# An AdaLN transformer block: a second fp32 bias product on TensorE in each group of key tiles, a later low half, and a rearranged start and end of the feed-forward part

## The diff under test

TensorE adds the bias of the last head in the second and the fourth key tile of each group instead of the fourth alone. VectorE makes the low half of queries and keys after the third score tile of a step instead of before its second bias addition. Around the start of the feed-forward part, ScalarE runs a SiLU of one column before its last evacuation of attention, and TensorE issues the first tile's gate and up products in three pieces, the first two ahead of the last `weigh`. At the end, the last two tiles are transposed into two banks at once, both ahead of the down products of these tiles, the last down product goes to a bank of its own, and VectorE orders its last steps otherwise.

```diff
@@ -329,12 +330,12 @@
         OUTER = (0, HG - 1)
 
         def bias_on_pe(u, o):
-            return o == 1 and u % QT == QT - 1
+            return o == 1 and u % QT in (1, 3)
 
         def biases_on_dve(b, u, o):
             if o == 0:
                 return b * UNITS + u + 1
-            return b * (QT - 1) * NG + (QT - 1) * (u // QT) + min(u % QT + 1, QT - 1)
+            return b * 2 * NG + 2 * (u // QT) + (1, 1, 2, 2)[u % QT]
...
@@ -1154,6 +1155,8 @@
                     f_xlift(F_LIFT[u])
                 if u in F_XT:
                     f_evac_xT(F_XT[u], F_XT[u] % 2)
+            act.wait_ge(svec_made, 4)
+            nc.scalar.activation(warm[:, :], svec[:, :], ACT.Silu).then_inc(silu_warm, 1)
             evac_out(B - 1, NG - 1)
 
 
@@ -1191,14 +1194,22 @@
                 nc.scalar.activation(f_hz, f_hn, ACT.Abs, scale=MAGIC).then_inc(f["hz"], 1)
                 if inside(2):
                     f_evac_xT(t + 2, j % 2)
-                if inside(-1):
+                if inside(-1) and inside(1):
                     f_evac_hT(t - 1, (j - 1) % 2, 0)
+
+            whole = PS[:, 1:3, :].rearrange("p b n -> p (b n)")[:, 0:KD * P].rearrange("p (c n) -> p c n", n=P)
+
+            def f_evac_last(t, s):
+                act.wait_ge(f["hT"], 2 * t + 2)
+                act.wait_ge(f["dn"], t - 1)
+                nc.scalar.activation(f_hT[:, s, 0:3, :], whole[:, 0:3, :], ACT.Copy).then_inc(f["hTe"], 1)
+                nc.scalar.activation(f_hT[:, s, 3:5, :], whole[:, 3:5, :], ACT.Copy)
+                nc.scalar.activation(f_hT[0:64, s, 5, :], whole[0:64, 5, :], ACT.Copy).then_inc(f["hTe"], 1)
 
             f_silu(0)
             steps(act, act_step)
-            f_evac_hT(TILES - 2, (TILES - 2) % 2, 1)
-            f_evac_hT(TILES - 1, (TILES - 1) % 2, 0)
-            f_evac_hT(TILES - 1, (TILES - 1) % 2, 1)
+            f_evac_last(TILES - 2, (TILES - 2) % 2)
+            f_evac_last(TILES - 1, (TILES - 1) % 2)
...
@@ -1437,8 +1448,6 @@
                 for what, k, g, idx in uses(b, u - 1, last) if u > 2 else ():
                     if what == "o":
                         divide(k, g, idx)
-                    if what == "p":
-                        qk_low(k, g)
                 if not bias_on_pe(v, 1):
                     add_bias(nb, v, 1)
                 if late(nb, v):
@@ -1446,6 +1455,9 @@
                 if prep and u in (5, 16):
                     aggregate(2 * (b + 2) + (u == 16))
                 maxima(kb, kg, tiles[2:3])
+                for what, k, g, idx in uses(b, u - 1, last) if u > 2 else ():
+                    if what == "p":
+                        qk_low(k, g)
                 if prep:
                     if u in (3, 4):
...
@@ -1576,7 +1588,7 @@
                 wait(dve, f["hn"], t - 1)
                 nc.vector.scalar_tensor_tensor(out=f_hb[:, j % 2], in0=up, scalar=1.0 / (WLIFT * XLIFT), in1=f_sa, op0=ALU.mult,
                                                op1=ALU.mult).then_inc(f["hb"], 1)
-                if inside(-3):
+                if inside(-3) and two:
                     f_residual(*tile_at(i, j, -3), t - 3, t + 3 if three else TILES)
                 hq.largest(t, f_hb[:, j % 2])
                 if two:
@@ -1585,9 +1597,14 @@
                 hq.scales(t, j % 2)
                 if two:
                     xq.take(t + 2)
+                if not two:
+                    hq.inverse(t)
                 if before:
                     hq.add(t - 1)
-                hq.inverse(t)
+                if two:
+                    hq.inverse(t)
+                else:
+                    f_residual(*tile_at(i, j, -3), t - 3)
                 if three:
                     f_centre(tile_at(i, j, 3)[0], t + 3, (j + 3) % QT, own_x)
                 if before:
@@ -1605,11 +1622,11 @@
                     xq.inverse(t + 3)
 
             steps(dve, dve_step)
+            hq.add(TILES - 1)
+            hq.take(TILES - 1)
             f_residual(B - 1, 1, TILES - 3)
-            for op in (hq.add, hq.take):
-                op(TILES - 1)
-            for t in (TILES - 2, TILES - 1):
-                f_residual(B - 1, t % QT, t)
+            f_residual(B - 1, 2, TILES - 2)
+            f_residual(B - 1, 3, TILES - 1, bank=0)
...
@@ -1880,13 +1897,16 @@
                 if u in F_XT:
                     pe.wait_ge(max_done, N_S * NG * B)
                     f_transpose_x(F_XT[u])
+                if u == UNITS - 2:
+                    f_gate_up(0, 0, (0,))
+
+
+            pe.wait_ge(biased_late, 2 * LEAD)
+            f_gate_up(0, 0, (S,))
             weigh(B - 1, UNITS - 1)
-
-
             for o in range(2):
                 pe.wait_ge(biased_outer[o], biases_on_dve(B - 1, UNITS - 1, o))
-            pe.wait_ge(biased_late, 2 * LEAD)
-            f_gate_up(0, 0)
+            f_gate_up(0, 0, (2 * S,))
             outputs_T(B - 1, NG - 1, misc(B - 1, "o3", True))
             for o in range(2):
                 pe.wait_ge(exp_outer[o], UNITS * B)
@@ -1905,13 +1925,25 @@
                     last = nc.tensor.transpose(pb[0:rows, k, :], f_hq[:, P * kc:P * kc + rows], ident[:, :])
                 last.then_inc(f["hT"], 1)
 
-            def f_down(t, s, chunks=range(KD)):
+            whole = PS[:, 1:3, :].rearrange("p b n -> p (b n)")[:, 0:KD * P].rearrange("p (c n) -> p c n", n=P)
+
+            def f_transpose_last(t, evacuated):
+                pe.wait_ge(f["hq"], t + 1)
+                pe.wait_ge(f["hb"], TILES)
+                pe.wait_ge(f["hTe"], evacuated)
+                for kc in range(KD):
+                    rows = min(P, INNER - P * kc)
+                    last = nc.tensor.transpose(whole[0:rows, kc, :], f_hq[:, P * kc:P * kc + rows], ident[:, :])
+                last.then_inc(f["hT"], 2)
+
+            def f_down(t, s, chunks=range(KD), bank=5):
                 if 0 in chunks:
                     pe.wait_ge(f["hTe"], 2 * t + 2)
-                    wait(pe, f["yg"], t)
+                    if bank == 5:
+                        wait(pe, f["yg"], t)
                 for kc in chunks:
                     rows = min(P, INNER - P * kc)
-                    last = nc.tensor.matmul(PS[:, 5, 0:D], f_hT[0:rows, s, kc, :], WDN[0:rows, kc, :], start=(kc == 0),
+                    last = nc.tensor.matmul(PS[:, bank, 0:D], f_hT[0:rows, s, kc, :], WDN[0:rows, kc, :], start=(kc == 0),
                                             stop=(kc == KD - 1))
                 if KD - 1 in chunks:
                     last.then_inc(f["dn"], 1)
@@ -1930,15 +1962,14 @@
                     f_transpose_x(t + 2)
                 if inside(-2):
                     f_down(t - 2, j % 2, range(4, KD))
-                if inside(-1):
+                if inside(-1) and inside(1):
                     f_transpose_h(t - 1, 0)
 
             steps(pe, pe_step)
-            f_transpose_h(TILES - 2, 1)
+            f_transpose_last(TILES - 2, 2 * (TILES - 2))
+            f_transpose_last(TILES - 1, 2 * (TILES - 1))
             f_down(TILES - 2, (TILES - 2) % 2)
-            f_transpose_h(TILES - 1, 0)
-            f_transpose_h(TILES - 1, 1)
-            f_down(TILES - 1, (TILES - 1) % 2)
+            f_down(TILES - 1, (TILES - 1) % 2, bank=0)
 
```

More of the change, by code:

```diff
@@ L133, in adaln_block @@
         svec = sb("svec", [P, 1])
+        warm = sb("warm", [P, 1])
         svec_down = sb("svec_down", [P, 1])
@@ L279, in adaln_block @@
             "st_middle", "st_copied", "biased_pool", "biased_late"))
-        exp_pool = sem("exp_pool")
+        exp_pool, silu_warm = sem("exp_pool"), sem("silu_warm")
         pv_done, ot_done = sem("pv_done"), sem("ot_done")
@@ L1558, in _, with f_residual @@
             xq = Chain("x", own_xs, f_xns, own_xs, f_xin, f_xn, f_xz, own_x, f_xr)
-            def f_residual(i, j, t, shifted=TILES):
+            def f_residual(i, j, t, shifted=TILES, bank=5):
                 dve.wait_ge(f["dn"], t + 1)
@@ L1565, in f_residual @@
                 wait(dve, f["out"], t)
-                nc.vector.tensor_tensor(own_x, PS[:, 5, 0:D], f_gb, ALU.mult).then_inc(f["yg"], 1)
+                nc.vector.tensor_tensor(own_x, PS[:, bank, 0:D], f_gb, ALU.mult).then_inc(f["yg"], 1)
                 dve.wait_ge(f["yg"], t + 1)
```

## The program it belongs to

```python
# x: (8, 512, 256), 16 heads of 16; the feed-forward part has 704 inner columns
h = layernorm(x) * (1 + ca) + sa                # sa .. gb: six rows of silu(c) @ wmod
x = x + ga * attention(h)
h = layernorm(x) * (1 + cb) + sb
x = x + gb * ffn(h)

def attention(x):
    pos_k, pos_q = heads(pe @ w_pos.T)
    tok_k, tok_q, tok_v = heads((layernorm(x) * gamma + beta) @ w_tok.T)
    attn = (tok_q @ tok_k.T + pos_q @ pos_k.T) / scale
    attn = attn + bias_table[k - q + 256]       # one value per head and distance
    return softmax(attn) @ tok_v

def ffn(x):                                     # fp4_linear: both operands rounded to
    gate, y = fp4_linear(x, w_gate), fp4_linear(x, w_up)   # FP4 in blocks of 16
    return fp4_linear(silu(gate) * y, w_down)
```

## Baseline

| | |
|---|---|
| time, median of 3 runs | 932.71 us (927.57 to 933.65) |
| the profiled execution: its time, its span | 933.03 us, 931.2 us |
| TensorE busy | 799.3 us (86%) |
| VectorE busy | 830.6 us (89%) |
| ScalarE busy | 644.7 us (69%) |
| GpSimd busy | 641.4 us (69%) |
| chain that ended last | PE 41%, ACT 22%, issue 12%, DVE 11% |

### Profiler output for the unedited kernel

How to read it: one execution, slowest core, us unless ns; L and a number is a source line. 1 busy time by engine, 2 the same in 40 slices (tenths; PEclk the granted TensorE clock), 3 DMA queues, 4 the chain that set the end, 5 groups by cost and what they waited for, 6 DMA issues and landing times.

```text
span 931.2 us, 15460 instructions
## 1 busy us (share of the span) xinstructions
PE 799.3 (86%) x4020; PEld 343.8 (37%) x4020; DVE 830.6 (89%) x2162; ACT 644.7 (69%) x1255; POOL 641.4 (69%) x685
## 2 busy tenths in 40 slices
PE   3545898898899989989989989987679999999996
PEld 1222222332332323323323323322236666666664
DVE  3799899999989989989989989998689999999983
ACT  3341698998998898898898898876535545444441
POOL 2357676986986887887788887672356666666662
PEclk9876899999999999999999999998999999999999
DMA  9886212122122122132132122120021112220310
GB/s 303 287 263 185 63 36 81 57 86 80 59 86 81 52 92 70 49 105 69 35 106 72 47 66 76 49 86 13 6 75 58 58 57 86 67 75 31 92 40 23
DMA packets 58263, 77.32 MB, mean 83 GB/s; under 512 B 8168, under 2 KB 48752, under 8 KB 58176
## 3 DMA queue, kind: packets, MB, share of 16 engines
q1 hardware_dynamic: 52096, 63.61, 22.1%
q10 hardware_dynamic: 6080, 12.73, 3.9%
HBM read 58.08 MB, written 17.97 MB: 82 GB/s over the span
## 4 chain that ended last, share of the span: by engine, by line
PE 41%; ACT 22%; issue 12%; DVE 11%; POOL 1%; DMA 1%; ACTq 1%; SPq 1%; DVEq 0%; POOLq 0%
PE PS L1873 12%; PE PS L1914 9%; ACT PT L1060 8%; PE PS L1795 5%; PE PS L1741 4%; DVE PS L1370 4%; PE PS L1778 3%; PE PS L1905 3%; ACT PM L1060 3%; ACT PT L1068 2%; DVE PT L1396 2%; ACT Xn L1074 2%; PE PS L1777 2%; ACT QHL L970 2%; DVE mx L1370 1%
## 5 line engine op out<-in xcount | busy, mean ns | idle before, releaser
L1370 DVE CUSTOM_DVE_ANT_0 PS<-PS,arena 128x512 f32<-128x512 f32 x512 | 342.8, 708 | 4.7 <-PE PS L1741 3.7
L1741 PE MATMUL PS<-KS,QS 112*128 112x512 f16 x512 | 200.1, 397 | 50.5 <-DVE mx L1370 34.4
L1060 ACT ACTIVATE PT<-PT 128x512 f32<-128x512 f32 (+1 forms) x288 | 207.6, 724 | 34.5 <-DVE PT L1396 20.9
L1778 PE MATMUL PS<-QS,KS 114*128 114x512 f16 x512 | 166.9, 388 | 21.2 <-ACT PM L1068 11.1
L708 POOL TENSOR_TENSOR PT<-PT,arena 128x512 f32<-128x512 f32 x120 | 151.5, 1272 | 35.7 <-ACT PT L1068 35.2
L1396 DVE TENSOR_TENSOR PT<-PS,arena 128x512 f32<-128x512 f32 x224 | 153.0, 685 | 12.9 <-PE PS L1778 12.2
L708 POOL TENSOR_TENSOR PM<-PM,arena 128x512 f32<-128x512 f32 x120 | 150.4, 1269 | 16.0 <-ACT PM L1068 15.7
L1795 PE MATMUL PS<-PT,Vc 128*32 128x512 f32 x768 | 141.3, 623 | 12.3 <-ACT PM L1060 5.4
L1741 PEld LDWEIGHTS PS<-KS,QS 112*128 112x128 f16 x512 | 49.9, 98 | 221.6 <-DVE mx L1370 117.5
L1873 PE MATMUL PS<-WGU,Vn 128*128 128x512 f16 (+1 forms) x576 | 126.5, 366 | 5.6 <-DVE arena L1577 2.9
L1914 PE MATMUL PS<-WDN,arena 128*128 128x256 f32 (+1 forms) x384 | 100.7, 393 | 1.9 <-ACT arena L1172 1.9
(11 more groups left out here) (176 smaller groups left out, 1319.9 us busy)
## 6 DMA issues: line engine op xcount, KB each, us to landing
qk_d<-QHL SPq DMA_DIRECT2D x32, 256.0 KB, 2.1
QS<-qk_d SPq DMA_DIRECT2D x64, 128.0 KB, 2.8
KS<-qk_d SPq DMA_DIRECT2D x64, 128.0 KB, 2.8
arena<-rows_h ACTq DMA_DIRECT2D x4, 1792.0 KB, 11.0
X<-x SPq DMA_DIRECT2D x8, 512.0 KB, 3.8
MODL<-mod_d SPq DMA_DIRECT2D x16, 256.0 KB, 3.7
wraw<-x SPq DMA_DIRECT2D x8, 512.0 KB, 3.6
x_d<-wraw SPq DMA_DIRECT2D x8, 512.0 KB, 2.9
```

The lines of the kernel that those rows point to most:

```text
L1060: nc.scalar.activation(p, p, ACT.Exp).then_inc(done, 1)
L1370: nc.vector.tensor_tensor_reduce(out=score_bank(N_S * g + t), in0=score_bank(N_S * g + t), in1=G[:, HG * g + t // QT, x0:x0 + S][:, ::-1], ...
L1741: nc.tensor.matmul(score_bank(N_S * g + t), QS[0:ROWS_S, h, P * qt:P * (qt + 1)], KS[0:ROWS_S, h, :], start=True, stop=True).then_inc(s_re ...
L1778: nc.tensor.matmul(bank, KS[0:ROWS_ST, h, P * kt:P * (kt + 1)], QS[0:ROWS_ST, h, :], start=not (j in OUTER and bias_on_pe(u, o)), stop=Tru ...
```

## A guess before measuring

The prediction took VectorE as the attention loop's fullest engine, with ScalarE the limit after a few per cent. It summed 932.7 - 20 (loop) - 3 (passage) - 2 (end) = 908 us, 8 times in 10 between 894 and 923.

## On the chip

The edit saved 1.3% of the run time.

The changed kernel takes 918.85 us (median of four runs, 915.32 to 921.33) against 930.95 us of the kernel before (927.57 to 933.65) in the same comparison: ratio 0.987, 95% interval 0.9842 to 0.9897, 12.1 us less. The predicted time was 908.

What follows compares the result with a forecast made beforehand.

Steps and rivals of the forecast that it cites:

- The passage and the end: Around the feed-forward part: table load and half the gate and up products move, 3 us; last transposes wait less, 2 us.
- The loop: Attention loop: 20.5 us of bias additions and up to 19.6 us of waiting leave VectorE's path; 20 us counted.
- That half: Attention loop: of 40 us off VectorE's path, 20 us count, as ScalarE becomes the limit and the bank frees later.
- the next limit: Attention loop: ScalarE, with 85.58 of 96 us its own work, becomes the limit after a few per cent.
- the bank that the low half frees later: Attention loop: the later low half frees the shared bank later, one reason to count only half of 40 us.
- The slower side: Attention loop: new products delay TensorE, later-freed bank holds transposes; loses some 15 us, 943 us; slower by over 1%: 0.06.

## Review

### Why the prediction came out on the right side, and with half of its size

The change made the kernel 12.1 us faster (930.95 to 918.85 us). The forecast was 908 us, 25 us less than the kernel before, with 894 to 923 as its range. The time lies in the range, and the forecast gain was twice the real one. The main cause is in the attention loop: 20 us were forecast for it and some 6 came, because work and waits taken from VectorE there uncover other chains of waits that are almost as long.

**The passage and the end: right.** At the passage to the feed-forward part the forecast moved a table load and half of the first gate and up products off the path, at the end it let the last transposes go ahead of a down product; these were put at 3 and 2 us. The traces show 4.5 (from 12.0 to 7.6 us between VectorE's last bias addition for a first head and its first product of gate and up) and 2.1 (from 20.8 to 18.6). With these parts alone the kernel took 923.25 us, 5.4 less than the kernel before on the same chip. The passage gave more than its sum: by the timelines ScalarE's table load of 1.28 us now runs while TensorE multiplies with the last values, and two thirds of the gate and up products, not half, go ahead of that. VectorE's wait for the last transposes of attention fell with it from 7.8 to 4.4 us. No run took these parts one by one.

**The loop: the term that was mis-sized, 20 us forecast, 6.0 in the profiled run.** The forecast put 40 us on VectorE's path, 20.5 of bias additions and 19.6 of waiting for ScalarE's high half, because VectorE was the fullest engine (90.20 of 96 us), and counted on half of them. That half was the step that failed. With the bias additions alone moved to TensorE (the low half of the queries and keys made early, as before) VectorE was busy 1.7 us less in a batch of 16 key tiles, and the batch took the same 70.8 us. With the low half alone moved the batch took 70.4 us, with both 70.1. And with 3.1 us per batch more taken from VectorE in the changed kernel, by row maxima over fewer columns, it stayed at 70.1 us. What VectorE was spared in the loop, it spent waiting for TensorE's scores: those waits grew by 24.3 us over the loop as the 19.6 went. The scores in turn wait, by the chain, for TensorE's own queue and for ScalarE's copies and exponentials. Of the batch before, the chain passed through VectorE for 9.6 us, through ScalarE for 29.6, through TensorE for 17.1, and 13.6 were issue, time without a wait that the profile shows. The 9.6 alone would have allowed the 2.5 us per batch that the forecast needed; it was the other chains that denied them. The additions were also over-priced: VectorE's busy time fell by 11.6 us in all, not by 20.5.

**A part of the 6.0 us is the clock.** In the profiles two batches before were 1.6 us longer than their neighbours, each with 3.4 us at half of TensorE's clock, and the same batches after had none. The loop without such stretches is some 3 us shorter, and no run shows whether the change has a part in the other 3.

**What the chain became.** After the change it runs through TensorE for 36.7 of 70 us a batch, where the bias products have 5.2 us. But with the second key tile's product left out, which takes 2.6 us of TensorE's busy time per batch, the batch went only from 70.1 to 69.4 us and the ratio from 0.987 to 0.9866. ScalarE, which the forecast took for the next limit, is the nearest to one: with 2.9 us of busy time per batch taken from its exponentials the batch fell to 68.9 us, and the time to 909.59 us. No one engine bounds the loop: what is taken from TensorE or ScalarE uncovers another chain after 0.7 or 1.1 us a batch. Which one comes next was seen only in part (with the later low half and one product it passes through the store of queries and keys and the transfer of the row maxima, 4.3 us of DMA in a batch), and two of the cuts together weren't tried.

**The two parts of the loop needed each other.** The forecast took them as a sum. The later low half alone (one bias product) left the time where the edges alone had it, 924.29 against 923.25 us: the wait of 19.7 us for the high half went, and 19.2 us of waits for scores came in its place, with 10.7 us in which TensorE stood before the transfer of the row maxima, which is issued behind the store of the low half. With the second product beside it that wait is 0.9 us. The second bias product alone (early low half) left a batch at 70.8 us. Both together gave 70.1. The forecast named the bank that the low half frees later; TensorE waited only 2.7 us in all for that bank with one product, and not at all with two, and what cost about as much as the later low half won was the store and the transfer behind it, which the forecast didn't name.

**The slower side didn't come.** It was that the new products, 33 us, would land on a TensorE that waits for exponentials in order. They took 0.86 us each, 28 us in all, and TensorE's waits for the exponential from PSUM came to 1.0 us over the whole loop. TensorE had been idle enough for them: its waits for VectorE's maxima fell from 26.3 to 11.4 us.

The Trainium skill's page "Perfetto Trace Analysis", section "Identifying the Most-Contended Engine", says to optimize the engine of the highest occupancy first, and to judge TensorE's room not by its matmuls' busy time but by its use of peak FLOPs and the busy share of its weight loads. In the first point this case doesn't agree: apart from TensorE's matmuls VectorE had the highest occupancy (66.43 of 70.8 us in the batch before, 64.91 of 70.10 after), and taking 1.7 us of it before and 3.1 us after brought nothing in a batch. In the second it agrees in part: TensorE's weight loads were busy 22.25 of 70.80 us before, and it took 32 more products without a longer loop; but with those products left out again a batch was 0.7 us shorter. The Trainium skill's page "ScalarE activation tables: per-element evaluation and per-set limits", section "What a function is on this engine", puts a table load at 1,283 ns; the trace agrees (1.28 us).

### What to carry to other kernels

Before the work taken from an engine is counted as time, look at the chain of waits in one steady period, and not at the busy share: VectorE's 94% said nothing of what its relief would give. Its share of the chain, 9.6 of 71 us, is only an upper bound, and here a loose one; a run that leaves some of the engine's work out shows how close the next chain is. A wait that is taken away is a gain only if what comes behind the moved instruction (here a store and the transfer queued behind it) isn't on the chain too, so price what is made later as well as what is freed. Short stages at the ends, where one engine waits for another in plain sight, gave nearly half of this gain for two small reorderings, and their sum could be read off the timeline. Measure a small gain on periods at the same granted clock, as executions of one of these kernels lay 10 us apart, the slowest at the lowest mean clock.

### What the runs showed of the hardware that wasn't expected

TensorE's granted clock falls for single stretches in the middle of a busy loop, and in the kernel before a batch with one is 1.6 us longer. The second and third batch of the kernel before, windows with busy times and the granted clock (the third number from the end):

```profile
171.90:242.70 70.80, 63.46 (x341) 22.25 (x340) 66.43 (x187) 63.76 (x115) 58.26 (x63) 1.00 0.23 74
242.70:315.10 72.40, 65.06 (x342) 22.50 (x341) 66.70 (x187) 63.76 (x115) 59.35 (x64) 0.98 0.23 73
```

The mean of 0.98 is one stretch of 3.4 us at the lower level (1.2 GHz), ahead of which TensorE had been as busy as in the batch before (53.36 us in the first 60.7 us of either). Between 120 and 600 us the kernel before has two of them, the changed kernel one. Of the other profiles, that with only the new start and end and that with the later low half but one product have two each, and the four others none. Such batches there, and that of the changed kernel, were 0.9 to 2.3 us longer than the same batch of the kernel before. Each kernel has one profile, so that this is no more than a hint that the change also spares such a stretch. The mean granted clock tells of more executions: with the later low half and one product, ten of one kernel went from 917.72 us at 0.972 to 927.80 at 0.964. At 1.6 us a stretch this weighs as much as the changes inside the loop, and only batches without one tell these apart.
